# Layer norm of the tokens: scale and shift on ScalarE in place of subtract and multiply on VectorE

## The edit

VectorE makes one value per row, `mv[4] = -mean * rstd`, in place of the one or two operations over the whole row. ScalarE then writes `xn` (and `xd` in the first layer) as `Identity(scale * x + shift)`. On ScalarE the work stands behind the exponentials and ahead of the copy of the values in the first layer, and behind the router's exponential and ahead of the copy of the attended heads in the second.

```diff
@@ -100,7 +100,7 @@
-        mv = sb("mv", [P, 2, 4])
+        mv = sb("mv", [P, 2, 5])
@@ -425,6 +426,23 @@
                 nc.scalar.activation(xT[0:64, 1, :], b[0:64, P:2 * P], ACT.Copy)
                 nc.scalar.activation(xT[:, 0, :], b[:, 0:P], ACT.Copy).then_inc(tokens_t_out, 1)
 
+            def normalise(u):
+
+                if u == 0:
+                    act.wait_ge(pool_filled, 5)
+                act.wait_ge(token_shift, u + 1)
+                if u >= 2:
+                    act.wait_ge(tokens_t, u - 1)
+                if u >= TILES + 2:
+                    act.wait_ge(states_t, u - TILES - 1)
+                n = P if u < TILES else DIM
+                scale, shift = mv[:, u % 2, 3:4], mv[:, u % 2, 4:5]
+                last = nc.scalar.activation(xn[:, u % 2, 0:n], hid[:, u % TILES, 0:n], ACT.Identity, bias=shift, scale=scale)
+                if u < TILES:
+                    twice = hid[:, u, P:DIM].unsqueeze(1).to_broadcast([P, 2, DIM - P])
+                    last = nc.scalar.activation(xd[:, u % 2], twice, ACT.Identity, bias=shift, scale=scale)
+                last.then_inc(tokens_normed, 1)
+
             def router_exp(u):
                 act.wait_ge(logits_shifted, u - TILES + 1)
                 nc.scalar.activation(rt[:, 2, :], rt[:, 1, :], ACT.Exp, accum_out=rt[:, 3, 0:1]).then_inc(router_exps, 1)
@@ -507,6 +525,7 @@
 
             act.wait_ge(halves_cleared, 1)
             embed_evac(0)
+            normalise(0)
             xt_evac(0)
             for u in range(UNITS + 2):
                 a, b = u - 1, u - 2
@@ -524,6 +543,7 @@
                         pt_evac(b)
                     if a >= 0:
                         exps(a)
+                    normalise(u + 1)
                     v_evac(u)
                     if u == 1:
                         embed_evac(1)
@@ -540,6 +560,8 @@
                     last_pt_evac()
                 if layer2:
                     router_exp(u)
+                    if u + 1 < UNITS:
+                        normalise(u + 1)
                     o_evac(b)
                     hw_evac(u)
                 if a < LAST:
@@ -679,22 +701,13 @@
                 nc.vector.tensor_scalar(mv[:, u % 2, 2:3], mv[:, u % 2, 1:2], LN_EPS, None,
                                         ALU.add).then_inc(token_variance, 1)
 
-            def normalise(u):
-                if u == 0:
-                    dve.wait_ge(pool_filled, 5)
+            def mean_shift(u):
+
                 dve.wait_ge(token_rstd, u + 1)
                 if u >= 2:
-                    dve.wait_ge(tokens_t, u - 1)
-                if u >= TILES + 2:
-                    dve.wait_ge(states_t, u - TILES - 1)
-                n = P if u < TILES else DIM
-                last = nc.vector.tensor_scalar(xn[:, u % 2, 0:n], hid[:, u % TILES, 0:n], mv[:, u % 2, 0:1],
-                                               mv[:, u % 2, 3:4], ALU.subtract, ALU.mult)
-                if u < TILES:
-                    twice = hid[:, u, P:DIM].unsqueeze(1).to_broadcast([P, 2, DIM - P])
-                    last = nc.vector.tensor_scalar(xd[:, u % 2], twice, mv[:, u % 2, 0:1],
-                                                   mv[:, u % 2, 3:4], ALU.subtract, ALU.mult)
-                last.then_inc(tokens_normed, 1)
+                    dve.wait_ge(tokens_normed, u - 1)
+                nc.vector.scalar_tensor_tensor(mv[:, u % 2, 4:5], mv[:, u % 2, 0:1], -1.0, mv[:, u % 2, 3:4],
+                                               ALU.mult, ALU.mult).then_inc(token_shift, 1)
 
             def x_rest(u):
 
@@ -837,7 +850,7 @@
 
             token(0)
             stats(0)
-            normalise(0)
+            mean_shift(0)
             x_rest(0)
             for u in range(UNITS + 2):
                 a, b = u - 1, u - 2
@@ -851,7 +864,7 @@
                     if a >= 0:
                         softmax_shift(a)
                     rope(u)
-                    normalise(u + 1)
+                    mean_shift(u + 1)
                     rotate_keys(u)
                     if u == 1:
                         embed_low(1)
```

More of the change, by code:

```diff
@@ L165, in vit_tower @@
         token_variance = sem("token_variance")
+        token_shift = sem("token_shift")
         tokens_normed = sem("tokens_normed")
```

## The computation

```python
def _layernorm(x, axis=-1, eps=1e-05):
    m = jnp.mean(x, axis=axis, keepdims=True)
    v = jnp.var(x, axis=axis, keepdims=True)
    return (x - m) / jnp.sqrt(v + eps)
...
    h = h + _L0_attn_ref(_layernorm(h, axis=-1), ...)   # 12 heads, rotary, causal
    h = h + _L0_ffn_ref(_layernorm(h, axis=-1), ...)    # router (2 of 8), low-rank experts on q, k, v, attention
    return h
```

## Baseline

| | |
|---|---|
| time, median of 3 | 188.34 us (188.26 to 189.68) |
| the profiled execution | 188.38 us, its span 186.6 us |
| PE busy | 168.2 us (90%) |
| DVE busy | 144.2 us (77%) |
| ACT busy | 77.7 us (42%) |
| POOL busy | 48.1 us (26%) |
| chain that ended last, by engine | PE 54%, DVE 35%, issue 5%, ACT 3%, DMA 2% |

### One profiled run, no edit

One profiled execution on the slowest core, in us unless ns is written; L12 is line 12 of the kernel. 1 busy time (PEld: TensorE's weight loads), 2 busy tenths in 40 slices (PEclk: granted clock), 3 DMA queues, 4 the chain that ended last, 5 costly groups with the idle time before them and its releaser, 6 DMA issues.

```text
span 186.6 us, 5544 instructions
## 1 busy us (share of the span) xinstructions
PE 168.2 (90%) x2202; PEld 146.8 (79%) x2202; DVE 144.2 (77%) x410; ACT 77.7 (42%) x242; POOL 48.1 (26%) x69
## 2 busy tenths in 40 slices
PE   7999987979999999889889899889898898988994
PEld 2589877659999987778778677879788797887973
DVE  6799999871134669998999998977879788796670
ACT  2783014040000214724724545456464554645541
POOL 8119925200310311614611323112111121110000
PEclk9999997897599999999999999999999999999999
DMA  6999500000000000000000000000000000000001
GB/s 196 350 415 444 219 0 0 4 0 0 0 4 2 0 4 0 0 5 4 0 4 2 5 4 0 4 0 4 5 23 4 21 21 4 25 0 26 21 5 46
DMA packets 3484, 8.70 MB, mean 47 GB/s; under 512 B 641, under 2 KB 1666, under 8 KB 3330
## 3 DMA queue, kind: packets, MB, share of 16 engines
q1 hardware_dynamic: 3314, 7.95, 11.2%
q10 hardware_dynamic: 144, 0.39, 0.7%
HBM read 7.56 MB, written 0.79 MB: 45 GB/s over the span
## 4 chain that ended last, share of the span: by engine, by line
PE 54%; DVE 35%; issue 5%; ACT 3%; DMA 2%; DVEq 0%
PE pso L932 7%; PE bank L1241 5%; PE ppt L932 5%; DVE xl L609 5%; DVE wg L586 3%; PE ppt L1191 3%; PE bank L1143 3%; DVE mx L740 2%; PE bank L1088 2%; PE bank L1093 2%; PE bank L1089 2%; PE bank L983 2%; DVE win L720 2%; DMA win<-in_tokw 2%; PE bank L1139 2%
## 5 line engine op out<-in xcount | busy, mean ns | idle before, releaser
L322 POOL TENSOR_TENSOR mv<-mv,cn 128x1 f32<-128x1 f32 x16 | 8.8, 550 | 59.1 <-DVE mv L679 59.1
L932 PE MATMUL pso<-xh,ws 128*128 128x240 f32 (+1 forms) x72 | 17.8, 363 | 2.3 <-DVE ws L601 2.1
L932 PEld LDWEIGHTS pso<-xh,ws 128*128 128x128 f32 x72 | 13.7, 227 | 4.5 <-issue 4.5
L479 ACT ACTIVATE pT<-ppt 128x444 f32<-128x444 f32 x15 | 8.3, 553 | 19.0 <-PE ppt L1191 13.6
L932 PE MATMUL ppt<-xh,ws 128*128 128x240 f32 (+1 forms) x72 | 16.2, 336 | 0.0
L1201 PE MATMUL ppt<-pT,vs 64*32 64x64 f32 x768 | 14.1, 221 | 2.2 <-ACT pT L479 2.1
L1201 PEld LDWEIGHTS ppt<-pT,vs 64*32 64x32 f32 x768 | 11.5, 105 | 4.4 <-ACT pT L479 3.5
L1191 PE MATMUL ppt<-cn,pr 128*128 128x128 f32 x90 | 14.0, 277 | 0.0
L472 ACT ACTIVATE pr<-pr 128x444 f32<-128x444 f32 x15 | 8.8, 587 | 11.8 <-DVE pr L742 11.8
L609 DVE TENSOR_TENSOR xl<-xin,xh 128x672 fp32r<-128x672 f32 x6 | 13.5, 2285 | 0.0
L1241 PE MATMUL bank<-lws,oT 128*128 128x192 f32 x64 | 13.2, 328 | 0.1
(11 more groups left out here) (205 smaller groups left out, 478.1 us busy)
## 6 DMA issues: line engine op xcount, KB each, us to landing
lws<-in_lw SPq DMA_DIRECT2D x1, 2124.0 KB, 15.6
xin<-in_x SPq DMA_DIRECT2D x6, 336.0 KB, 6.7
win<-in_tokw SPq DMA_DIRECT2D x3, 576.0 KB, 8.2
win<-in_tokw SPq DMA_DIRECT2D x2, 384.0 KB, 8.3
out<-hid SPq DMA_DIRECT2D x8, 96.0 KB, 1.6
win<-in_tokw ACTq DMA_DIRECT2D x1, 384.0 KB, 3.6
cn<-in_con SPq DMA_DIRECT2D x1, 326.0 KB, 8.4
gb<-in_tokgb SPq DMA_DIRECT2D x1, 30.0 KB, 3.2
```

Source lines behind the costliest of these rows:

```text
L322: nc.gpsimd.tensor_tensor(mv[:, u % 2, 3:4], mv[:, u % 2, 2:3], cn[:, C_HALF:C_HALF + 1], ALU.pow).then_inc(token_rstd, 1)
L479: nc.scalar.activation(pT[:].rearrange("p (y b) s q -> p y (b s) q", y=2)[:, :, :, 0:SEQ], ppt[:, :, 0:3 * P].rearrange("p y (g q) -> p y ...
L932: mm = pe.matmul(patches(bank[2 * ih + b0], a), ws[:, c, k, part * P:(part + 1) * P], moving(v[:, c], a, half, ih), start=opens, stop=clos ...
```

## Measured

The kernel now needs 3.5% more time.

| | before | after |
|---|---|---|
| time, median of 10 runs each, on the same chips | 189.51 us (187.93 to 189.92) | 196.51 us (193.63 to 197.86) |
| ratio, 95% interval | 1 | 1.0347 (1.0292 to 1.0403) |
| the profiled execution / its span | 188.38 / 186.6 us | 196.75 / 195.0 us |
| VectorE busy | 144.2 us | 139.2 us |
| ScalarE busy | 77.7 us | 85.2 us |

The change makes the kernel 3.5% slower. Disturbed runs are left out of the ratio, so it is not quite the quotient of the two medians. At 1.0347, on about 189 us, the loss is 6.5 us. The forecast had the direction and a third of the size.

A forecast was written before the change was run, and what follows sets the result against it. First-layer passes were bound by the loop through normalisation, transposes and ScalarE's copy, second-layer passes by router and TensorE; 188.3 + 1.4 (layer one) + 0.9 (layer two) = 190.6 us, 8 times in 10 between 188.9 and 192.6.

The forecast's parts named there:

- What sets a first-layer pass: First layer, 7.05 us pass: loop of rope, normalise, TensorE's transposes, ScalarE's copy, VectorE's low part; VectorE's saved 0.6 us becomes idle.
- The idle piece before the change: First-layer pass: VectorE's last idle piece, 0.26 us, ends each time with ScalarE's copy of the transposed tokens.
- What a ScalarE operation costs its queue: First layer: two ScalarE normalising operations start some 0.16 us apart; values' copy behind them delays transposes about 0.12 us.
- The sum: Whole kernel: first layer 3 x 0.35 + 3 x 0.12, about 1.4 us; second, seven passes, about 0.9 us; total 190.6 us.
- The tiny VectorE operation: First-layer loop: the added small VectorE operation ahead of the hand-over to ScalarE, taken at about 0.23 us.
- The way to the other side: VectorE's busy time limits passes; 0.6 us in seven first-layer passes, 0.18 in layer two saved; about 183 us; over 1% faster: 0.06.

## Review

### Why the prediction was right about the direction and wrong about the size

The main cause: the normalisation runs on ScalarE as operations with two per-row operands, and these stand in the queue ahead of work that TensorE waits for (the copy of the values in the first layer, that of the attended heads in the second). Each operand lengthens an operation by about 93 ns (478 ns for 128 columns with both, 386 with one, 292 with none). With plain copies in the same place, which leave the normalisation out, the loss between the first and the last softmax maximum fell from 6.3 to 2.7 us; with the long operations left long but moved behind the urgent copies it fell to 2.8 us; with both it was 0.35 us, and the time 1.0014 (0.9967 to 1.0061) of the kernel before.

- **What sets a first-layer pass.** The forecast named the loop from the rope products over the normalisation, the transposes and ScalarE's copy to the low part of the transposed tokens on VectorE, and said that VectorE's saved time would turn into idle time before the low part. Right: VectorE's idle time there went from 3.9 to 12.5 us, its busy time down by 5.0 us, and every pass of the first layer got longer. The idle piece before the change, given as 0.26 us each time, is that in four passes; it is 0.04 us in the last and nothing in the one ahead of the weight splits.
- **What a ScalarE operation costs its queue: this step failed.** The forecast let two normalising operations start "some 0.16 us apart", taken from a pair of plain copies of 96 columns. In the trace after they start 0.40 us apart, and the copy behind starts another 0.39 us later. From the first of them to the copy of the values that is 0.79 us, with plain copies in their place 0.42 us. In the last first-layer pass the loss was 0.54 us (6.58 to 7.12) where 0.12 was forecast. In the three passes in which ScalarE also splits the second layer's weights it was 0.71 us (7.05 to 7.76) where 0.35 was. In the second layer the 192-column operation keeps ScalarE for 0.45 us, and the pass grew by 0.28 us where 0.1 to 0.15 was forecast.
- **That this was the step, and not the rest of the sum,** shows in the kernel with plain copies in the same place: there the passes were 0.34 us longer than before with the weight split (forecast 0.35), 0.17 in the last two of the first layer (forecast 0.12), and 0.10 in the second layer (forecast 0.1 to 0.15). The places in the queue had been judged rightly; the operations were priced as if they had no operands. One pass falls out of this, that ahead of the weight splits: priced at 0.12 us, it lost 0.44 us with plain copies and 0.81 us (6.71 to 7.52) in the changed kernel.
- **The sum.** Forecast were 1.4 us for the first layer and 0.9 for the second. Measured were 4.0 and 2.3 us between the first and the last softmax maximum, and 0.5 us ahead of the first that the forecast had left out (the first units' normalisation). These 6.8 us agree with the 6.5 us of the timed ratio.
- **The tiny VectorE operation** was taken at 0.23 us and took 0.15 us in 14 of its 16 places; there the term was too dear, and hid a little of the other error. In the other two it took 0.38 us, and one of these lies in the pass ahead of the weight splits, where 0.23 us more than elsewhere goes most of the way to the extra loss of 0.27 us.
- **The way to the other side,** that VectorE's busy time is the limit and its saving comes through at about 183 us, did not occur. With plain copies on ScalarE, put behind its urgent work, VectorE was busy for 138.5 us in place of 144.2, and the time was still that of the kernel before, within its interval of half a per cent either way.

The profiled execution of the changed kernel took 196.75 us, and it lost 8.4 us of span, not 6.8. The other 1.5 us lie ahead of the first changed instruction (54.57 and 56.10 us up to the statistics of tile 0). The experiments' kernels reached that point between 52.96 and 56.76 us, the one with the whole first layer changed earliest of all, so this is how one execution differs from the next and not the change.

The Trainium skill, page "ScalarE: Activation LUTs", section "What ACT_TABLE_LOAD costs", gives 186 ns plus 0.833 ns a column for an operation with immediate scale and bias, about 93 ns more for each per-partition pointer operand, and an overlap of about 93 ns between neighbours. The traces agree: by it 128 columns come to 293, 386 and 479 ns, measured 292, 386 and 478; and the next operation starts 386 ns later, measured 0.39 to 0.40 us. An estimate of the forecast's step from that section would have been 0.39 in place of 0.16 us. The same page's section "Rules for kernel authors" puts plain additions and products on VectorE rather than ScalarE, for VectorE's speed per element in bf16; this kernel has 32-bit floats. In this case the change against that rule cost 3.5%, though it was the operations' length and place that decided: as plain copies behind the urgent ones, with the normalisation left out, they cost nothing that can be told from the noise.

### What to carry to other kernels

Price an operation by its form: its operands as well as its columns, and by how long it keeps the next one out, not only by its own duration. Before moving work to an engine that looks idle (42% here), list what will stand behind it in that engine's queue and who waits for that; the same long operation cost 0.28 us a pass ahead of a copy that TensorE wanted and 0.01 us three places further back. Work taken off an engine only shortens a loop if the loop does not run over the other engine's answer as well: 5 us less of VectorE bought nothing. No kernel that still normalised on ScalarE was shown to be back at the time before: with the operations further back in the queue the ratio was 1.0172 (1.0068 to 1.0276), with ScalarE doing the second layer alone it was 1.0105 (0.9958 to 1.0252), an interval that holds 1, but from the first to the last softmax maximum that kernel took 2.2 us more.

### What the runs showed of the hardware that was not expected

- A per-row operand of a ScalarE operation costs 92 to 94 ns, scale and shift alike, with 128 columns (478, 386 and 292 ns with two, one and none) and with 192 (549, 455 and 363 ns).
- TensorE's granted clock can fall to 1.2 GHz inside the passes too, where the seven other profiles had it at 2.4 GHz throughout. In the run with the first layer alone on ScalarE, TensorE had stood idle 0.79 us for the copy of the values, right before a stretch of 3.6 us at 0.53 that cost 1.2 us. The changed kernel had idle pieces of 0.78 us in the same place and no such fall in its profiled execution, so it is not shown that the idle time is what brings it.
- Ahead of the first changed instruction the same instructions took 52.96 to 56.76 us from one profiled execution to the next. In the profile before, the granted clock was 0.61 from 30 to 33 us and 0.50 from 45 to 51 us; in the profile after it was 1.00 from 30 to 36 us and 0.50 from 42 to 51 us. When the low stretches come differs; what decides it was not tried.
